# Two attention layers on one core: products with v for two chunks at a time, projection parts between the chunks, transposed maxima in another bank

### What is the reference?

```python
def attention_layer(v, W_qkv, b_qkv, W_proj, b_proj):   # v: group norm of x
    q, k, v = heads(W_qkv @ v + b_qkv)                  # 8 heads x 32 channels x 1024 tokens
    attn = softmax(einsum('bhct,bhcs->bhts', q, k) / sqrt(32))
    out = einsum('bhts,bhcs->bhct', attn, v)
    return W_proj @ out + b_proj

x = x + attention_layer(group_norm(x), layer 0)
x = x + attention_layer(group_norm(x), layer 1)
```

### What was edited?

The products with v of two chunks are done together, at the odd chunks and two to three chunks behind, where they were done at every chunk, one behind. All projection parts stand at the end of even chunks. At odd chunks the matmuls for the maxima go ahead of the scores. The transposed maxima go to a part of `acc` that is free at that time (only the first still uses `misc`), are made right after the scores of chunk 2, and TensorE waits for their copy before the denominators, which now are at chunk 3. Steps of the norm, reciprocals and evacuations are moved in the tables. After the last head two chunks are left over for the end, not one.

```diff
 EARLY_AT = {
-    0: ((4, 0), (4, 0), (4, 1, 1), (4, 2, 0)),
-    1: ((4, 4), (4, 4), (4, 5, 1), (4, 6, 0)),
...
+    0: ((3, 6), (4, 0), (4, 1, 0), (4, 1, 1)),
+    1: ((4, 2), (4, 2), (4, 3, 0), (4, 3, 1)),
+    2: ((4, 4), (4, 6), (4, 7, 0), (4, 7, 1)),
+    3: ((5, 0), (5, 0), (5, 1, 0), (5, 1, 1)),
+    4: ((5, 2), (5, 4), (5, 5, 0)),
+    5: ((5, 6), (5, 6), (5, 7, 0)),
+    6: ((6, 0), (6, 2), (6, 3, 0)),
+    7: ((6, 4), (6, 4), (6, 5, 0)),
+    8: ((6, 6), (7, 0), (7, 1, 0), (7, 1, 1)),
+    9: ((7, 2), (7, 4), (7, 5, 0), (7, 5, 1)),
 }
 LATE_AT = {
     10: ((0, 0), (0, 0), (0, 1, 0), (0, 1, 1)),
-    11: ((0, 4), (0, 5), (0, 6, 0), (0, 6, 1)),
+    11: ((0, 2), (0, 4), (0, 5, 0), (0, 5, 1)),
 }
 OUT_AT = {
-    0: ((1, 3), (1, 4), (1, 5, 0)),
-    1: ((1, 6), (1, 7), (2, 0, 1)),
-    2: ((2, 1), (2, 1), (2, 2, 0)),
-    3: ((2, 4), (2, 4), (2, 5, 0)),
+    0: ((1, 0), (1, 2), (1, 3, 0)),
+    1: ((1, 4), (1, 4), (1, 5, 0)),
+    2: ((1, 6), (1, 6), (1, 7, 0)),
+    3: ((2, 0), (2, 0), (2, 1, 0)),
 }
...
-ROOT_BEFORE = (3, 1)
+ROOT_BEFORE = (2, 5)
...
-NORMED_AT = [((3, 3, 0), (3, 3, 1)), ((3, 4, 0), (3, 4, 1)),
-             ((3, 5, 0), (3, 5, 1)), ((3, 6, 0), (3, 6, 1))]
-LOW_AFTER = [(3, 3), (3, 4), (4, 1), (4, 1)]
+NORMED_AT = [((3, 0, 0), (3, 1, 0)), ((3, 1, 1), (3, 2, 0)),
+             ((3, 3, 0), (3, 4, 0)), ((3, 5, 0), (3, 6, 0))]
+LOW_AFTER = [(3, 1), (3, 2), (3, 3), (3, 4)]
...
-AV_AT = {c: (c - 1,) for c in range(CHUNKS)}
-DEN_AT, TRANSPOSE_AT, EVAC_MAX_AT, INVERT_AT, NORMALIZE_AT = 2, 2, (2, 1), [(3, 1), (4, 1)], (5, 1)
-HIGH_OUT_AT, LOW_OUT_AT = (5, 1), (6, 1)
+AV_AT = {1: (-2, -1), 3: (0, 1), 5: (2, 3), 7: (4, 5)}
+LEFT = 2
+DEN_AT, TRANSPOSE_AT, EVAC_MAX_AT, INVERT_AT, NORMALIZE_AT = 3, 2, (2, 1), [(4, 0), (5, 0)], (5, 1)
+HIGH_OUT_AT, LOW_OUT_AT = (6, 0), (6, 1)
...
+        def max_bank(i, h):
+            if isinstance(i, int) and i == 0 and h == 0:
+                return misc[0:CHUNKS, 0:P]
+            return acc[h % 2][0:CHUNKS, TQ:TQ + P]
...
-                nc.tensor.transpose(misc[0:CHUNKS, 0:P], neg_max[:, h % 2, :], idn[:, :]).then_inc(max_tr, 1)
+                nc.tensor.transpose(max_bank(i, h), neg_max[:, h % 2, :], idn[:, :]).then_inc(max_tr, 1)
...
                         for u in range(HALVES):
-                            score(i, h, c, u)
+                            if c % 2 == 0:
+                                score(i, h, c, u)
                             for ahead, k in max_pieces(first, h, c, u):
                                 if h + ahead < HEADS:
                                     score_for_max(i, h + ahead, k)
                                 elif not last:
                                     score_for_max(i + 1, h + ahead - HEADS, k)
+                            if c % 2 == 1:
+                                score(i, h, c, u)
+                        if c == TRANSPOSE_AT:
+                            if h + 1 < HEADS:
+                                transpose_max(i, h + 1, None)
+                            elif not last:
+                                transpose_max(i + 1, 0, None)
...
                         if c == DEN_AT:
+                            if not (last and h == HEADS - 1):
+                                pe.wait_ge(max_evac, HEADS * i + h + 2)
                             if h > 0:
                                 denominators(i, h - 1, last)
...
-                        if c == TRANSPOSE_AT:
-                            if h + 1 < HEADS:
-                                transpose_max(i, h + 1, prev)
-                                prev = (max_evac, HEADS * i + h + 2)
...
-            left = [CHUNKS + chunk for chunk in AV_AT[0]]
+            left = range(CHUNKS - LEFT, CHUNKS)
```

More of the change, by code:

```diff
@@ L81 @@
     10: ((0, 0), (0, 0), (0, 1, 0), (0, 1, 1)),
-    11: ((0, 4), (0, 5), (0, 6, 0), (0, 6, 1)),
+    11: ((0, 2), (0, 4), (0, 5, 0), (0, 5, 1)),
 }
 OUT_AT = {
[4 rows of a table removed]
-}
-STATS_AT = {0: (1, 7, 1), 1: (2, 1, 1), 2: (2, 2, 1), 3: (2, 5, 1)}
-AGGREGATE_AT, MEAN_AT, DEVIATION_AT, SECOND_AT = (2, 6, 0), (2, 7), (3, 0, 0), (3, 0, 0)
-VARIANCE_AT, VAR_AT = (3, 1), (3, 1, 1)
-ROOT_BEFORE = (3, 1)
[4 rows of a table added]
+}
+STATS_AT = {0: (1, 3, 1), 1: (1, 5, 1), 2: (1, 7, 1), 3: (2, 1, 1)}
+AGGREGATE_AT, MEAN_AT, DEVIATION_AT, SECOND_AT = (2, 2, 0), (2, 3), (2, 4, 0), (2, 4, 0)
+VARIANCE_AT, VAR_AT = (2, 5), (2, 6, 0)
+ROOT_BEFORE = (2, 5)
 NORMED = [(t, u) for u in range(HALVES) for t in range(CT)]
-NORMED_AT = [((3, 3, 0), (3, 3, 1)), ((3, 4, 0), (3, 4, 1)),
-             ((3, 5, 0), (3, 5, 1)), ((3, 6, 0), (3, 6, 1))]
-LOW_AFTER = [(3, 3), (3, 4), (4, 1), (4, 1)]
-AV_AT = {c: (c - 1,) for c in range(CHUNKS)}
-DEN_AT, TRANSPOSE_AT, EVAC_MAX_AT, INVERT_AT, NORMALIZE_AT = 2, 2, (2, 1), [(3, 1), (4, 1)], (5, 1)
-HIGH_OUT_AT, LOW_OUT_AT = (5, 1), (6, 1)
+NORMED_AT = [((3, 0, 0), (3, 1, 0)), ((3, 1, 1), (3, 2, 0)),
[5 more added lines that the diff above has]
+HIGH_OUT_AT, LOW_OUT_AT = (6, 0), (6, 1)
 WARM_UP = 9
@@ L530, in evac_max @@
                 wait(act, shift_in[h % 2], 16 * (4 * i + h // 2))
-                nc.scalar.copy(neg_max_t[:, h % 2, :], misc[0:CHUNKS, 0:P]).then_inc(max_evac, 1)
+                nc.scalar.copy(neg_max_t[:, h % 2, :], max_bank(i, h)).then_inc(max_evac, 1)
             def normalize(i, n, img, a):
@@ L891, in denominators @@
                 rest = [*range(sums_of(h, last) + 1, CHUNKS)]
-                left = len(AV_AT[0])
-                order = [*rest[:-left], -1, *rest[-left:]] if where is misc else [*rest, -1]
+                order = [*rest[:-LEFT], -1, *rest[-LEFT:]] if where is misc else [*rest, -1]
                 for c in order if parts is None else parts:
@@ L1034, in body @@
                                 denominators(i - 1, HEADS - 1, False)
-                        if c == TRANSPOSE_AT:
-                            if h + 1 < HEADS:
-                                transpose_max(i, h + 1, prev)
-                                prev = (max_evac, HEADS * i + h + 2)
-                            elif not last:
-                                transpose_max(i + 1, 0, prev)
-                                prev = (max_evac, HEADS * (i + 1) + 1)
                         if not last:
```

### What did one profiled run look like?

One profiled execution on the slowest core, in us unless ns is written; L12 is line 12 of the kernel. 1 busy time (PEld: TensorE's weight loads), 2 busy tenths in 40 slices (PEclk: granted clock), 3 DMA queues, 4 the chain that ended last, 5 costly groups with the idle time before them and its releaser, 6 DMA issues.

```text
span 618.5 us, 12784 instructions
## 1 busy us (share of the span) xinstructions
PE 586.1 (95%) x4210; PEld 316.0 (51%) x4210; DVE 451.4 (73%) x774; ACT 347.6 (56%) x664; POOL 459.6 (74%) x226
## 2 busy tenths in 40 slices
PE   4979999999999999999998999999999999999997
PEld 3644544455655554355654555445565555444434
DVE  4486898686677788776577688877767787888634
ACT  3414666765555645855555555585556664555672
POOL 1605898798777977888677697679867798779892
PEclk9998999999999999999999999999999999999999
DMA  7530233311234322223331332330233432134002
GB/s 289 128 77 1 53 69 70 86 37 43 61 101 104 71 51 61 54 60 70 69 69 57 87 70 52 87 83 20 54 70 70 137 69 51 48 90 105 18 18 87
DMA packets 25236, 44.80 MB, mean 72 GB/s; under 512 B 5968, under 2 KB 16208, under 8 KB 25168
## 3 DMA queue, kind: packets, MB, share of 16 engines
q1 hardware_dynamic: 25168, 43.94, 28.4%
HBM read 4.33 MB, written 2.10 MB: 10 GB/s over the span
## 4 chain that ended last, share of the span: by engine, by line
PE 81%; DVE 8%; ACT 5%; issue 3%; DMA 1%; POOL 0%; ACTq 0%; SPq 0%; DVEq 0%; POOLq 0%
PE score_t L841 21%; PE acc L882 20%; PE score_q L858 17%; PE misc L911 14%; PE acc L900 5%; DVE max_part L635 4%; ACT probs L581 2%; ACT v_next L542 2%; DVE rden L655 1%; PE misc L868 1%; PE score_q L841 1%; PE score_t L911 1%; DVE bn L683 1%; DVE xs L677 1%; ACT xn_hi L542 1%
## 5 line engine op out<-in xcount | busy, mean ns | idle before, releaser
L635 DVE TENSOR_REDUCE max_part<-score_q 128x1 f32<-128x512 f32 x512 | 331.0, 681 | 130.5 <-PE score_q L858 128.2
L484 POOL TENSOR_TENSOR psums<-psums,probs 128x1024 f32<-128x1024 f32 x148 | 352.5, 2382 | 28.0 <-ACT probs L581 13.4
L581 ACT ACTIVATE probs<-score_t 128x512 f32<-128x512 f32 x496 | 273.1, 597 | 160.4 <-PE score_t L841 151.9
L841 PE MATMUL score_t<-q_stack,k_stack 97*128 97x512 f32 x496 | 218.1, 442 | 13.5 <-ACT probs L581 10.4
L858 PE MATMUL score_q<-k_stack,q_stack 96*128 96x512 f32 x512 | 205.9, 406 | 2.6 <-DVE max_part L635 1.9
L882 PE MATMUL acc<-probs,v_now 128*32 128x256 f32 x2048 | 164.0, 392 | 0.0
L484 POOL TENSOR_TENSOR psums<-probs 128x1024 f32<-128x1024 f32 x32 | 76.2, 2382 | 96.0 <-ACT probs L581 95.7
L841 PEld LDWEIGHTS score_t<-q_stack,k_stack 97*128 97x128 f32 x496 | 93.4, 189 | 99.0 <-ACT probs L581 75.3
L858 PEld LDWEIGHTS score_q<-k_stack,q_stack 96*128 96x128 f32 x512 | 97.9, 192 | 20.0 <-DVE max_part L635 6.7
L882 PEld LDWEIGHTS acc<-probs,v_now 128*32 128x32 f32 x2048 | 40.4, 108 | 93.7 <-issue 55.7
L655 DVE RECIPROCAL rden<-acc 128x128 f32<-128x128 f32 x62 | 58.5, 947 | 11.1 <-PE acc L900 11.1
(11 more groups left out here) (113 smaller groups left out, 408.5 us busy)
## 6 DMA issues: line engine op xcount, KB each, us to landing
q_stack<-qk_hi SPq DMA_DIRECT2D x64, 128.0 KB, 2.3
k_stack<-qk_hi SPq DMA_DIRECT2D x64, 128.0 KB, 2.3
attn<-head_out SPq DMA_DIRECT2D x124, 64.0 KB, 2.0
q_stack<-qk SPq DMA_DIRECT2D x32, 128.0 KB, 2.3
k_stack<-qk SPq DMA_DIRECT2D x32, 128.0 KB, 2.4
v_now<-v_next SPq DMA_DIRECT2D x6, 512.0 KB, 3.1
xs<-in_x SPq DMA_DIRECT2D x4, 512.0 KB, 5.9
probs<-in_w SPq DMA_DIRECT2D x4, 512.0 KB, 6.0
```

Source lines behind the costliest of these rows:

```text
L484: nc.gpsimd.tensor_tensor(total, probs[:, 0, :] if a == 1 else total, probs[:, a, :], ALU.add).then_inc(sum_done, 1)
L581: nc.scalar.activation(probs[:, c, HALF * u:HALF * u + HALF], score_bank(i, h, c, u)[:, :], ACT.Exp, scale=SCALE).then_inc(exp_done, 1)
L635: nc.vector.tensor_reduce(max_part[:, h % 2, k:k + 1], score_q[(UNITS * h + k) % MAXBANKS][:, :], AX_X, ALU.max, negate=True).then_inc(max ...
L841: nc.tensor.matmul(score_bank(i, h, c, u)[:, :], k_stack[0:SHIFT + 1, slot, P * c:P * c + P], q_stack[0:SHIFT + 1, slot, HALF * u:HALF * u ...
```

### How fast was the old version?

| | |
|---|---|
| median of 3 runs | 627.72 us (621.1 to 628.6) |
| profiled execution: own time / span | 620.34 / 618.5 us |
| TensorE busy | 586.1 us, 95% of the span |
| VectorE busy | 451.4 us, 73% |
| GpSimd busy | 459.6 us, 74% |
| ScalarE busy | 347.6 us, 56% |
| TensorE's share of the chain that ended last | 81% |
| score matmul waited for the exponential (TensorE) | 10.4 us in 20 waits |
| projection waited for the copy of the maxima (TensorE) | 2.5 us in 6 waits |
| granted TensorE clock, mean | 0.991 |

### What was expected?

TensorE was taken to set the end, with 81% of the chain and 586.1 of 618.5 us busy. Terms: 40 - 10 - 1 + 2 - 1 = 30 us gained, to about 597 us; range 584 to 612.

### Faster or slower?

Change in run time: -3.7%.

The changed kernel takes 601.9 us (median of 4 runs, 600.4 to 603.1); the kernel before had 628.2 us beside it (621.1 to 634.1). The ratio is 0.963, 95% interval 0.958 to 0.968. One run of the kernel before, 634.1 us, counts as slow and is left out of the ratio; the other three have a median of 627.7 us. By the ratio the gain is 23 us. The profiled executions are 603.1 and 620.3 us, so the two traces lie 17 us apart where the medians lie 26 apart: the kernel before spreads over 13 us here from run to run, and its trace is quicker than any of these runs.

What follows compares the result with a forecast made beforehand.

Steps and rivals of the forecast that it cites:

- round trips between full-width and 32-column matmuls: TensorE going from score matmuls to products with v and back: 0.32 us saved per pair, 40 us over about 124 pairs.
- restarts: First score matmul after the narrow ones holds its successor 0.34 us; 0.11 of the 0.32 us per round trip.
- The waits of the odd chunk's scores: Second half of odd-chunk scores waits for ScalarE's exponentials, about 0.1 plus 0.1 us, in some 53 bare pairs: 10 us back.
- The strongest way to the other side: Odd-chunk scores stall 0.3 us or more in nearly every pair, giving back all 40 us: near 628 us, no faster.
- VectorE has less slack; I take 1 us for that: Reciprocals still fall on two neighbouring chunks while VectorE has less slack: 1 us lost.
- The two terms together: Waits of the odd chunk's scores for ScalarE, 10 us, and VectorE's smaller slack, 1 us, both as losses.
- From the last exponential to the end: The kernel's end gets one more chunk of products and sums: 0.9 us lost.
- The waits of projections and transposes: Waits of projections for the copy of the maxima, 2.5 us, were to go.

### Why was the prediction right, and where its steps were not?

**The main cause: half of the round trips between full-width and 32-column matmuls.** The forecast was that one trip per two chunks in place of one per chunk saves 0.32 us a pair and 40 us in all. The trace has 127 groups of narrow matmuls where there were 255, and one pair costs 0.34 us less. With the products put back to one chunk at a time, and all else of the change kept, the kernel took 624.4 us against 601.9, and before it was 626.6: with the rest of the change in place, the pairs carry the gain. The Trainium skill, TensorEngine Tiling (Array Packing), section Tiling Modes, Key Properties, says that changing the tiling mode drains TensorE. The trace agrees that such a change costs time, though not on what it is spent: two groups of the same narrow kind follow each other after 0.45 us, and the way out to a full-width matmul takes 0.57. Of the 40 us, 32 show when the starts of all matmuls of the two traces are sorted by what follows what (26 in entries, exits and the narrow groups, 6 in restarts, the hold of 0.11 us that the first full-width matmul puts on its successor). The restarts give less than forecast; the new waits bring restarts of their own.

**The waits of the odd chunk's scores: the mechanism was right, the term was not.** The forecast gave 10 us back, because the two score banks are wanted again before the exponentials (1.24 and 1.78 us after the first score) have emptied them. In the changed kernel the waits ahead of scores fell instead, from 15.8 to 9.9 us. Part of them is hidden behind the waits for VectorE: with VectorE's work halved they were 14.8 us. But the hazard is real, and it is what the rest of the change is for: with the pairs alone, put into the kernel before, those waits were 38.5 us, TensorE ran 44 us at half clock (1.2 GHz), and the kernel took 640.4 us, slower than before; at the same granted clock it is 8 to 11 us slower. With the maxima ahead of the scores in odd chunks as well it took 616.8, and with the projection parts between the chunks and the transposed maxima in another bank 601.9; these last two were not taken apart. The strongest way to the other side, that stalls give back all of the gain, happened to the pairs without the other parts.

**The mis-sized step: "VectorE has less slack; I take 1 us for that".** The waits ahead of the matmuls for the maxima grew from 0.8 to 18.4 us. VectorE had one piece of 0.68 us for each of the 512 matmuls before as after, but TensorE now comes by faster, and two of VectorE's reciprocals of 0.95 us still fall on neighbouring chunks. With VectorE reducing only half of each piece those waits were 1.3 us and the kernel took 579.4 us, 22.5 us less. The same edit to the kernel before gained 7 us at the same granted clock, so VectorE held that kernel too, but less. Putting the maxima ahead of the scores trades one wait for the other: with that order undone alone the waits for scores were 28.0 us and those for maxima 3.1, and the time 608.8 us, 7 us more. The two terms together, 11 us in the forecast, came to about 12 (17.6 more for the maxima, 5.9 less for scores). That their sum was close is luck: both terms were wrong, and the errors cancelled.

**What the sum did not have: the clock.** The granted clock is the share of TensorE's full 2.4 GHz that a stretch or a run is given. In the profiled executions TensorE ran 23.9 us at 1.2 GHz where it was 10.2 before. Two heads of the inner iterations that run the same instructions took 17.49 us at full clock and 18.64 with 2.8 us at half clock, two others 17.37 and 19.99 with 5.6 us: 0.41 and 0.47 us lost for each. At 0.45 the 13.7 us more are 6 us. By the Trainium skill, TensorE: Matmul & The Clock Gate, section Terms, the penalty is about the throttled time times (1 - K/N), with K/N the share of the clock, here one half: an estimate of 6.8 us. The trace's own 0.45 gives less and is used here. The falls came behind stops of TensorE, such as one of 1.26 us between two matmuls for the maxima while VectorE was busy; another head had the same stop and no fall, so the stop alone does not decide it. The clock parts the two traces but not the medians: in 21 runs recorded with their clock the kernel before was granted 0.964 to 0.989, against 0.991 in its trace, and the changed kernel 0.979 to 0.985.

**Smaller terms.** From the last exponential to the end it took 15.0 us and not 12.1, where 0.9 us more was forecast: beside the two chunks left over, TensorE waits 1.9 us for GpSimd's last sum, as GpSimd's sums take 2.38 us each before and after while the last head takes 8.9 us where it took 11.1. With the products put back to one chunk at a time this stretch was 12.9 us, without that wait. The waits of projections and transposes fell by 3.8 us; 2.5 was forecast.

**The total.** The forecast was 30 us less (597 us), the medians say 26, and the two profiled executions 17, the kernel before having been quick in its own. The direction and the range held. At the same granted clock it is 22 to 24 us (600.4 and 601.3 us at 0.985 against 623.0 to 624.4 at 0.986; 602.5 and 603.1 at 0.979 against 626.6 to 627.8 at 0.978), and the two traces say the same: 17 us and the 6 of the clock. So the change is worth some 7 us less than was forecast. The medians lie closer to the 30 because the kernel before had runs with less clock, which is luck and no part of the forecast.

### What carries over to other kernels?

Where TensorE alternates between full-width and narrow tiled matmuls, count the changes of kind, price one from the starts in the timeline, and make longer groups. Then look at once at what the narrow group had covered: here it gave ScalarE time to empty the score banks, and without other work put in that place (projection parts, the maxima ahead of the scores) the pairs made the kernel slower. Compare runs at the same granted clock where it is recorded: here runs of the kernel before differ by 14 us with it, as much as half of the gain. When TensorE gets faster, add up the work of the engine behind it per pair of chunks, not over the whole kernel: VectorE at 73% of the span looked free and held TensorE in the pairs where its reciprocals fall.

### What was not expected of the hardware?

- The clock can fall behind short stops. In the trace after, once the start-up was over, TensorE went to half clock at 81.5, 98.6, 327.3 and 381.9 us, and shortly ahead of each there was a distance between two matmul starts of 1.2, 1.3, 3.2 and 1.3 us. The kernel with pairs alone had seven falls, five of them after its start-up and away from the change from one iteration to the next. A wait can so cost more than its length. But six more stops of 1.24 to 1.26 us in the trace after, and two of 1.73 us in the trace before, were followed by none; what decides between them these traces do not show.
- Parts of a change can be worth less than nothing alone and much together. By the medians, against the 626.6 us of before: pairs alone +14 us, tables, order and bank alone -2 us (a ratio of 1.000, no difference), all together -25 us. At the same granted clock they are about +9, +3 and -23 us.
- The kernel with single products kept within 1.3 us over 10 runs, all at a granted clock of 0.990 to 0.992; the kernel before spread over 14 us in 13 runs on the same chip, at 0.964 to 0.989. The spread is that of the clock; why one kernel is always granted the same and the other not, nothing here says.
